# Scores moved three steps nearer to the maxima, constants and copies moved to other engines and times

**Profiler page.** The page is one execution under the profiler, slowest core; times in us unless marked ns, Lnnn a source line. Parts: engine busy times, 40 slices in busy tenths (PEclk is TensorE's granted clock), DMA queues, the critical chain, the costliest instruction groups (busy, mean ns, idle before and its releaser), DMA issues. The chain is left out here.

```text
span 1479.7 us, 32861 instructions
## 1 busy us (share of the span) xinstructions
PE 1203.0 (81%) x8239; PEld 623.9 (42%) x8240; DVE 1123.5 (76%) x3348; ACT 897.8 (61%) x2012; POOL 662.6 (45%) x772
## 2 busy tenths in 40 slices
PE   5246379994379989989989989999999988839998
PEld 4135369992012223323323323323322322229998
DVE  6898476663388898898899889889889887136665
ACT  3257335561007777777777777777777777705555
POOL 3127775554144234535635635534544521154555
PEclk7555589996559999999999999999999999958999
DMA  8022423330332233133123123223323210023332
GB/s 243 0 84 103 132 74 100 103 101 26 71 65 58 40 64 80 43 53 90 56 53 87 57 65 69 67 58 66 72 54 66 67 44 7 18 73 99 102 103 81
DMA packets 92186, 107.04 MB, mean 72 GB/s; under 512 B 12523, under 2 KB 77348, under 8 KB 92068
## 3 DMA queue, kind: packets, MB, share of 16 engines
q1 hardware_dynamic: 77984, 76.79, 22.3%
q0 software_dynamic: 10752, 26.30, 5.3%
q10 hardware_dynamic: 3332, 2.56, 0.7%
HBM read 61.74 MB, written 43.07 MB: 71 GB/s over the span
## 5 line engine op out<-in xcount | busy, mean ns | idle before, releaser
L1123 DVE TENSOR_REDUCE neg<-p_max 128x1 f32<-128x512 f32 x1024 | 679.2, 682 | 123.4 <-PE p_max L1344 122.4
L1259 ACT ACTIVATE prob<-p_s 128x512 f32<-128x512 f32 x1024 | 563.0, 599 | 239.7 <-PE p_s L1316 232.1
L1344 PE MATMUL p_max<-k_t,q_t 48*128 48x512 bf16 x1024 | 336.4, 397 | 62.0 <-DVE neg L1123 36.4
L1316 PE MATMUL p_s<-q_t,k_t 64*128 64x512 bf16 x1024 | 334.2, 385 | 28.7 <-ACT prob L1259 27.4
L1330 PE MATMUL p_o<-prob,val 128*32 128x512 f32 x2048 | 273.4, 605 | 10.5 <-ACT o_t L1265 9.5
L837 ACT ACTIVATE hid<-p_hid,pack 128x128 f32<-128x128 f32 x576 | 164.2, 368 | 171.5 <-PE p_hid L797 171.5
L1344 PEld LDWEIGHTS p_max<-k_t,q_t 48*128 48x128 bf16 x1024 | 71.8, 94 | 387.5 <-DVE neg L1123 337.5
L797 PE MATMUL p_hid<-xn_t,w_blk 128*128 128x128 f32 x1152 | 157.1, 281 | 4.6 <-DVE w_blk L752 2.5
L806 PE MATMUL p_res<-w_sb,hid 128*128 x1152 | 156.3, 279 | 1.4 <-DVE res L764 1.1
L752 DVE COPY w_blk<-w_sb 128x512 f32 x144 | 74.7, 519 | 103.2 <-PE p_hid L797 78.9
L797 PEld LDWEIGHTS p_hid<-xn_t,w_blk 128*128 128x128 f32 x1152 | 144.4, 197 | 5.6 <-DVE w_blk L752 3.2
(11 more groups left out here) (225 smaller groups left out, 1548.0 us busy)
## 6 DMA issues: line engine op xcount, KB each, us to landing
x_blk<-sorted SPq DMA_DIRECT2D x144, 128.5 KB, 2.0
q_t<-kept SPq DMA_DIRECT2D x192, 64.0 KB
kept<-parts SPq DMA_DIRECT2D x31, 384.0 KB, 2.7
k_t<-kept SPq DMA_DIRECT2D x180, 64.0 KB
xb<-x SPq DMA_DIRECT2D x16, 256.0 KB, 3.8
xr<-x SPq DMA_DIRECT2D x16, 256.0 KB, 3.2
q_t<-neg_t SPq DMA_DIRECT2D x192, 4.0 KB
sorted<-pads SPq DMA_DIRECT2D x2, 1028.0 KB, 7.1
```

The costliest lines, as they stand in the source:

```text
L1123: dve.tensor_reduce(neg[:, j, 2 * g + a:2 * g + a + 1], max_bank(n)[:], AX.X, ALU.max, negate=True)\
L1259: act.activation(prob[s % 2][:, k, :], p_s[k % 2][:], ACT.Exp, scale=SCALE)\
L1316: pe.matmul(p_s[k % 2][:], k_t[b % 3][rows, h // 2, t * P:(t + 1) * P], q_t[b % 3][rows, h // 2, :], start=True, stop=True).then_inc(s_don ...
L1344: pe.matmul(max_bank(n)[:], q_t[b % 3][rows, g, j * P:(j + 1) * P], k_t[b % 3][rows, g, :], start=True, stop=True).then_inc(max_done, 1)
```

**Timings so far.**

| | before |
|---|---|
| time, median of 3 runs (lowest to highest) | 1481.59 us (1480.83 to 1483.22) |
| the profiled execution's own time | 1482.0 us |
| its span | 1479.7 us |
| busy: PE / DVE / ACT / POOL | 1203.0 / 1123.5 / 897.8 / 662.6 us |
| reductions of the maxima on DVE (1024, L1123) | 679.2 us busy |
| exponentials on ACT (1024, L1259) | 563.0 us busy |
| first block of `experts(0)` loaded | issue at 187.36 us |
| first instruction of `attention` | 344.15 us |
| first tile of maxima | 392.76 us |

**Task.**

```python
x = x + attn_a(layernorm(x))     # scores a row of 512 tokens, picks the top 128 of them, adds mirrored tokens there
x = x + ffn(layernorm(x))        # 8 experts, each token goes to the one with the largest logit: LN, W1, relu, W2
x = x + attn_b(layernorm(x))     # w_qkv, 16 heads of width 8, rotary embedding, softmax, w_out
x = x + ffn(layernorm(x))        # the same experts again

# attn_b, for each of 16 images of 512 tokens:
scores = jnp.einsum('blhd,bmhd->bhlm', q, k) * scale
attn = jax.nn.softmax(scores, axis=-1)
out = jnp.einsum('bhlm,bmhd->blhd', attn, v).reshape(B, L, D)
```

**Change tried.**

- The scores, exponentials and values of an image run 13 steps behind its maxima (`AHEAD = 3`); a few small steps in the rows move by one to three steps to fit.
- The six DMAs that put half an image's negative maxima into `q_t` become two, by another order of the columns of `neg_p`.
- `spread` writes and reads back each of the three parts as soon as it is ready, and `kept` is laid out so that a row of `q_t` is contiguous in DRAM.
- The five projections of the first image go to five different PSUM banks, and VectorE rotates its k straight from PSUM.
- Zeros and ones for `q_t`, `k_t`, `val` and `pads` were set by GpSimd in `route`, `experts(0)` and at the end of `attention`. VectorE now sets them in `setup`; the second and third buffer of `q_t` and `k_t` are copied from the first by four DMAs that ScalarE issues in `experts(0)`.

```diff
@@ -163,7 +163,7 @@
...
-    kept = [[dram(f"kept{n}{k}", (P, 3, L), BF16) for k in range(2)] for n in range(2)]
+    kept = [[dram(f"kept{n}{k}", (3, DH, H, L), BF16) for k in range(2)] for n in range(2)]
...
@@ -357,6 +357,16 @@
                                 dve.wait_ge(prod_done, 2 * q + k + 1)
                                 dve.tensor_reduce(rw[:, 16 * q + 8 * k:16 * q + 8 * k + 8], prod[k][:], AX.X, ALU.add)\
                                    .then_inc(score_done, 1)
+
+                        for k in range(3):
+                            dve.memset(val[k][:], 0.0).then_inc(val_set, 1)
+                        dve.memset(q_t[0][:].bitcast(F32), 0.0).then_inc(rows_set, 1)
+                        dve.memset(k_t[0][:].bitcast(F32), TWO_ONES).then_inc(rows_set, 1)
+                        dve.wait_ge(val_set, 3)
+                        for k in range(3):
+                            by_head = val[k][:, 0:TPB * H * NV].rearrange("p (j h d) -> p j h d", j=TPB, d=NV)
+                            dve.memset(by_head[:, :, :, DH:DH + 1], 1.0).then_inc(val_set, 1)
+                        dve.memset(pads[:, :, 0:2 * D], 0.0).then_inc(rows_set, 1)
...
-                        fill_pads(pool, pads, pad_ready)
+                        pool.iota(pads[:, :, 2 * D].bitcast(I32), [[P, pads.shape[1]]], base=T, channel_multiplier=1)\
+                            .then_inc(pad_ready, 1)
...
@@ -837,7 +826,12 @@
                                 last = act.activation(hid[:, k % 2, c, :], p_hid[k % 2][:, c, :], ACT.Relu,
                                                       bias=b1_t[:, bass.ds(e * FC + c, 1)])
                             last.then_inc(hid_ready, 1)
+                            if n == 0 and isinstance(i, int) and 1 < i < RING:
+                                of, k = ((q_t, 1), (q_t, 2), (k_t, 1), (k_t, 2))[i - 2]
+                                act.dma_start(of[k][:], of[0][:]).then_inc(rows_out, 16)
                         over_blocks(act, RING, relu, 0)
+                        if n == 0:
+                            act.wait_ge(rows_out, 64)
...
-                        if n == 0:
-                            clear(pool, -1)
-
-                        def send_and_clear(i, k):
-                            send(i, k)
-                            if n == 0 and isinstance(i, int) and i < RING:
-                                clear(pool, i)
-                        over_blocks(pool, 0 if n else RING, send_and_clear, 0)
+                        over_blocks(pool, 0, send, 0)
...
+            AHEAD = 3
...
-                neg_p = sb("neg_p", [P, TPB, PARTS, 2, 4], BF16, to=own)
+                neg_p = sb("neg_p", [P, TPB, 2, PARTS, 4], BF16, to=own)
...
+                def score_step(b, s):
+
+                    at = STEPS * b + s + AHEAD
+                    return at // STEPS, at % STEPS, 0 <= at < STEPS * B
...
@@ -958,14 +950,23 @@
 
                 def rotate_and_split(e, o, b, k):
 
-                    e.wait_ge(proj_ready, PROJ * b + 2 * k + 2)
-                    o.mark(e.tensor_tensor(by_cos[k][:], raw_t[k][0][:], turn_t[0][:], ALU.mult))
-                    o.run(e.tensor_tensor(by_sin[k][:], raw_t[k][1][:], turn_t[1][:], ALU.mult))
+                    raw = raw_t[k]
+                    if b == 0 and k == 1:
+                        raw = p_s
+                        e.wait_ge(proj_done, 3)
+                    else:
+                        e.wait_ge(proj_ready, PROJ * b + 2 * k + 2)
+                    o.mark(e.tensor_tensor(by_cos[k][:], raw[0][:], turn_t[0][:], ALU.mult))
+                    if b == 0 and k == 1:
+                        e.wait_ge(proj_done, 4)
+                    o.run(e.tensor_tensor(by_sin[k][:], raw[1][:], turn_t[1][:], ALU.mult))
                     o.run(e.tensor_tensor(rest[k][:], by_cos[k][:], by_sin[k][:], ALU.add))
-                    need(e, parts_out[k], 16 * b)
+                    need(e, parts_out[k], 16 * PARTS * b)
                     o.run(e.tensor_copy(parts[k][:, 0, :], rest[k][:]))
+                    e.sem_inc(parts_ready[k], 1)
                     o.run(e.tensor_tensor(rest[k][:], rest[k][:], parts[k][:, 0, :], ALU.subtract))
                     o.run(e.tensor_copy(parts[k][:, 1, :], rest[k][:]))
+                    e.sem_inc(parts_ready[k], 1)
                     o.run(e.tensor_tensor(rest[k][:], rest[k][:], parts[k][:, 1, :], ALU.subtract))
                     o.run(e.tensor_copy(parts[k][:, 2, :], rest[k][:]))
                     e.sem_inc(parts_ready[k], 1)
...
                 def spread(queue, b, k):
 
-                    hold(queue, parts_ready[k], b + 1, passed)
                     hold(queue, s_done, GH * STEPS * (b - 2), passed)
                     to = (q_t, k_t)[k][b % 3]
                     order = ((0, 0, 0, 1, 1, 2), (0, 1, 2, 0, 1, 0))[k]
                     hold(queue, rows_in[k], 192 * (b - 1), passed)
-                    queue.dma_start(kept[b % 2][k], parts[k][:]).then_inc(parts_out[k], 16)
-                    hold(queue, parts_out[k], 16 * (b + 1), passed)
-                    kept_rows = kept[b % 2][k].rearrange("(a g d) s t -> a s d g t", a=2, d=DH)
-                    for a in range(2):
+                    for part in range(PARTS):
+                        hold(queue, parts_ready[k], PARTS * b + part + 1, passed)
+                        by_row = kept[b % 2][k][part]
+                        queue.dma_start(by_row.rearrange("d g t -> g d t"), parts[k][:, part, :]).then_inc(parts_out[k], 16)
+                        hold(queue, parts_out[k], 16 * (PARTS * b + part + 1), passed)
                         for n in range(6):
-                            at = a * SLOT + n * DH
-                            queue.dma_start(to[at:at + DH, :, :], kept_rows[a, order[n]]).then_inc(rows_in[k], 16)
+                            if order[n] == part:
+                                for a in range(2):
+                                    at = a * SLOT + n * DH
+                                    queue.dma_start(to[at:at + DH, :, :], by_row[:, a * PAIRS:(a + 1) * PAIRS, :])\
+                                        .then_inc(rows_in[k], 16)
...
 
                             hold(sp, negT_ready, 2 * b + part + 1, passed)
-                            for k in range(PARTS):
-                                for a in range(2):
-                                    row = a * SLOT + MROW + k
-                                    sp.dma_start(q_t[b % 3][row:row + 1, 4 * part:4 * part + 4, :],
-                                                 neg_t[part][8 * k + 4 * a:8 * k + 4 * a + 4, :]).then_inc(neg_in[part], 16)
+                            for a in range(2):
+                                row = a * SLOT + MROW
+                                sp.dma_start(q_t[b % 3][row:row + PARTS, 4 * part:4 * part + 4, :],
+                                             neg_t[part][4 * PARTS * a:4 * PARTS * (a + 1), :]).then_inc(neg_in[part], 16)
...
+                            p_proj = p_b if b else (p_b, p_a, p_s[0], p_s[1], p_o)[i]
                             act.wait_ge(proj_done, PROJ * b + i + 1)
                             if i == 4:
                                 need(act, o_done, STEPS * (b - 2))
+                                if b == 0:
+                                    act.wait_ge(rot_step0, 2)
                                 act.activation(by_head(val[b % 3])[:, :, :, 0:DH],
-                                               p_b[:].rearrange("p (j h d) -> p j h d", j=TPB, d=DH), ACT.Copy)\
-                                   .then_inc(proj_ready, 1)
+                                               p_proj[:].rearrange("p (j h d) -> p j h d", j=TPB, d=DH), ACT.Copy)\
+                                   .then_inc(proj_ready, 1 if b else 3)
                                 return
                             k = i // 2
                             if b == 1 and k == 1:
                                 act.wait_ge(rot_step0, 3)
                             elif b:
                                 act.wait_ge(rot_step, 2 * ROT_STEPS * (b - 1) - (0 if k or b == 1 else ROT_STEPS) + 3)
-                            act.activation(raw_t[k][i % 2][:], p_b[:], ACT.Copy).then_inc(proj_ready, 1)
+                            act.activation(raw_t[k][i % 2][:], p_proj[:], ACT.Copy).then_inc(proj_ready, 1)
...
                             for s in range(STEPS):
-                                if valid(c):
-                                    exps(b, s, 0)
-                                if valid(c):
-                                    exps(b, s, 1)
+                                now, t, scoring = score_step(b, s)
+                                if scoring:
+                                    exps(now, t, 0)
+                                    exps(now, t, 1)
...
-                                if s in (2, 3, 4, 5) and valid(c + 2):
+                                if s in (2, 3, 4, 5) and valid(c + 2) and (b + 2 or s < 4):
...
```

(97 more changed lines are left out.)

10 lines of the change are left out of this document (1 added, 9 removed).

**After the run.** The edit cost 9.5% of the run time.

The changed kernel takes 1621.95 us (median of 4 runs, 1618.75 to 1627.07) against 1482.24 us for the kernel before in the same comparison: a ratio of 1.0946, with a 95% interval of 1.0924 to 1.0969. That is some 140 us slower. The profiled execution took 1627.07 us, and its span is 1625.0 us against 1479.7 us.

A forecast was written before the change was run, and what follows sets the result against it. VectorE's maxima and the ordered TensorE-ScalarE exchange together bound each middle row of the attention; gains lie at stage ends. 12 + 8.8 + 3.5 + 4 - 1 - 5 = 22 us, so 1459 us, range 1443 to 1473.

The forecast's parts named there:

- The middle of the attention: Middle rows of the attention: nothing gets smaller; later maxima and ScalarE's waiting charged 0.3 us for each of 15 rows, about 5 us.
- The rival that the prediction named: Attention rows: three parts keep the queue long, maxima late every row; 2 us for each of 15, about 1484 us; slower 0.05.
- The start of the attention: Attention start: five banks and k read from PSUM start rotation about 7 us earlier; 12 us gained, not 20.
- The end of the attention: Last image's scores, alone at 2.94 us a step: three steps fewer gain 8.8 us, whole unless rows slow down.
- The memsets moved from GpSimd to VectorE: Routing and experts: GpSimd's memsets no longer hold up VectorE, gaining 3.5 and 4 us; VectorE's own in setup charged 1 us.

**Why the prediction was wrong.**

The main cause: moving the scores three steps nearer to their maxima brought forward the moment at which TensorE wants the first half of the negative maxima, while writing and reading back the three bf16 parts of q and k one by one made the queue that carries these maxima longer. Both meet in SyncE's queue, and TensorE waited 135.3 us there, 9.0 us on average for each of 15 images. With the two DMAs of the maxima issued by ScalarE and all else of the change kept, the kernel took 1474.25 us instead of 1621.95 us and that wait was 5.1 us.

- **The middle of the attention, charged with 0.3 us for each of 15 rows (a row is one image with 16 steps).** This is the step that failed. The prediction named the right place, that SyncE's reads of k end shortly before the maxima are wanted, but took the end of the queue over from the kernel before. A row measured 10 us more (63.6 against 53.5 us). Of these, 9.0 us are the wait itself. The rest came with a lower clock: the mean granted clock of TensorE from 392 to 1290 us was 0.88 where it had been 0.97, and the matmuls of the scores took 403 instead of 385 ns. With the maxima issued by ScalarE the clock was 0.97 again, these matmuls took 386 ns, and a row 53.3 us. The stretch in which SyncE writes q and k of an image and issues their reads grew from 19.5 to 30.8 us, with six waits for writes in place of two; with the three writes kept and one wait for all three it took 23.7 us. The price of a wait was in the trace before the change: there k's write, behind twelve reads of q, held SyncE from 634.74 to 640.55, 5.8 us. In the changed kernel the maxima had 4.2 us from the end of their copy to the moment at which TensorE wanted them. Issued by ScalarE they took 4.8 us for this in one image (804.79 to 809.62), so even ScalarE's queue was only just in time.
- **The rival that the prediction named.** It said that three parts in a row could keep the queue so long that the maxima arrive late in every row, priced this at 2 us a row and 1484 us, and gave "slower" a chance of 0.05. The mechanism was right and the size was five times too small.
- **The queue seems to have two costs.** The first is shown: the maxima leave late, 9.0 us after their copy. With one wait for three writes they left 1.9 us after their copy, and the kernel still took 1558.45 us, as their transfer was through only 6.5 us after the end of its issue, behind twelve reads in the same queue; from ScalarE's queue it took 2.65 us with SyncE's reads of k under way. There only six reads had been issued just before, so how much of this is the number of reads, and how much the queue, was not taken apart. The Trainium skill, page "DMA: Bandwidth & Descriptors", section "Queues, rings and completion order", states that each DMA engine takes the descriptors of one queue's ring in order, that SyncE and ScalarE each have a ring of their own on the same 16 engines, and that an engine alternates between queues. The two landings agree with it. Of starting DMAs on several engines the Trainium skill says on the same page, in "Issuing engines are not separate DMA queues", that it only saves the time on the sequencer that it takes to start the DMA, which is usually small relative to the DMA itself. Here two DMAs an image started by ScalarE saved 148 us, as SyncE's waits and reads no longer stood ahead of them, and the measurement decides.
- **The start of the attention, 12 us expected from five banks, an earlier rotation of k and earlier reads; 2.3 us lost.** k's rotation did begin 5.8 us earlier. But from there to the first maxima it took 34.3 us instead of 26.3 us, with six writes where there had been two, and 24 reads of 64 KB as before: two of k's writes in a row came back 9.2 and 7.8 us after the end of their issue, each behind reads, and q's in 9.0 and 7.8 us. The prediction had taken off 8 us for three writes and reads that follow one another. In three other kernels with the same start (one with the scores 16 steps behind again, two with the DMAs of the maxima moved) it took 47.7 to 50.4 us from the first instruction of the attention to the first maxima, against 50.3 us here and 48.6 us in the kernel before, so the term is nothing rather than a steady loss.
- **The end of the attention, 8.8 us expected from three steps less behind the last image.** With the maxima on ScalarE's queue, the time from the last transposition of `hn` (the normalised image) to the last product with v was 141.6 us, and with the scores 16 steps behind again 151.5 us: 9.9 us gained. From there to the first load of the last stage it took 38.6 us instead of 34.4 us, so 4.2 us went back to the chain behind the last image. The size of the gain was right, but the prediction had said that it comes back whole, and 5.7 us were kept.
- **The memsets moved from GpSimd to VectorE: 3.5 us expected in routing and 4 us in the experts, 1 us charged.** VectorE's copy at the start of routing fell from 3.66 to 0.29 us, as expected. But VectorE's own memsets cost 4.1 us at the start of setup, not 1, as the timeline of VectorE shows:

```profile
8.21 3.47 DVE L369 MEMSET pads<- 128x4096 f32 x1 [0.78 <-issue]
11.60 3.13 DVE L375 BATCH_NORM_STATS2 st<-tiles 128x6 f32<-128x128 f32 x16
```

Before, the statistics began at 7.52, when the input was there. So the experts began 0.5 us later than before (0.5 to 1.9 us in all six kernels run with these memsets). In the experts TensorE's 4.6 us of waiting for VectorE ahead of the first products went to zero, and yet from the first load to the first instruction of the attention it took 156.9 us, as before (156.8 us). The view by stretches shows what differed there (length, then busy time of each engine with its count, granted clock, DMA share and GB/s):

```profile
197.00:205.00 8.00, 6.56 (x57) 6.18 (x56) 4.87 (x19) 4.39 (x16) 3.91 (x4) 1.00 0.79 288
205.00:225.00 20.00, 18.03 (x120) 17.28 (x121) 8.56 (x33) 7.11 (x26) 6.07 (x7) 0.74 0.54 195
```

The DMA share, with ScalarE's four copies of 1 MB, is 0.79 and 0.54, where it was 0.24 and 0.26, and the granted clock of the second stretch is 0.74, where it was 0.91. In five other kernels with the same copies the experts took 154.6 to 157.7 us; in the three in which the clock of that stretch was 0.91, at a DMA share of 0.57 to 0.60, they took 154.6 to 154.9 us, some 2 us less than before. So the copies alone do not take the gain each time; what does was not tried.

- **What the change is worth without the wait.** With the maxima on ScalarE's queue the kernel took 0.9943 of the time before, some 8.5 us less. The prediction's terms without its charge for the middle add up to 27 us. So the forecast of 22 us would have been too high even without the step that failed.

**What to carry to other kernels.**

Before a consumer is moved nearer to its producer, follow the data through every queue on its way, and count from the trace what stands ahead of it there and how long each wait in that queue lasts; a queue that is busy for half the time (here 30.8 of 63.6 us) can still be full at the one moment that counts. Here a wait for a write took longer behind reads in the same queue (5.3 us behind six, 2.4 us alone), so cutting one round trip into three can make the queue longer even though each part starts earlier. A small transfer with a deadline did best here on a queue with nothing else in it at that time.

**What was not expected of the hardware.**

- A write of 128 KB held SyncE for 2.4 us from its issue when it stood alone (795.21 to 797.61), and for 4.0 and 5.3 us behind four and six reads of q (806.38 to 810.35, 799.71 to 804.99). At the start of the stage, where two queues were reading at once, it held ScalarE's queue for 8.3 to 9.7 us (381.01 to 389.31, 369.84 to 379.57).
- With the rows contiguous in DRAM the queue q1, which carries SyncE's DMAs, had 65,504 packets, and with the old layout and all else of the change kept 86,336, for the same 76.79 MB. With the old layout the kernel took 1615.99 us in one run against 1621.95 us: no gain from the new one was seen.
- A copy of eight numbers a partition took VectorE 3.66 us while GpSimd set 4096 numbers a partition to zero, and 0.29 us without that.
